# Layer 2 scan: decay exponentials one step ahead of the tile's ReLUs, tile pieces over three steps, bank loaded in two parts

### Which function is being tuned?

```python
# attention part of layer 2: selective scan
delta = jax.nn.softplus(dt_lo @ W_dt + dt_bias)
A = -jnp.exp(A_log)
def step(h, inp):
    dt_t, B_t, C_t, u_t = inp
    dA = jnp.exp(dt_t[..., None] * A)
    h = h * dA + (dt_t * u_t)[..., None] * B_t[:, None, :]
    y = jnp.einsum('bdn,bn->bd', h, C_t)
    return (h, y)
...
# feed-forward part of layer 2: per selected bank
h = jax.nn.relu(jnp.einsum('bsd,edh->bseh', tensor, W1) + b1)
y = jnp.einsum('bseh,ehm->bsem', h, W2) + b2
```

### What does the change do?

On ScalarE the exponentials of step g+1 are taken in step g, ahead of that step's ReLUs, and the head work is done one step later, behind the exponentials. A tile's pieces lie in three successive steps (transpose; hidden; output) instead of two, and TensorE's order inside a step becomes output, hidden, sums, transpose. The transpose goes to the PSUM bank of the output (`SMALL`) instead of that of the hidden matmuls (`WORK`). The tile's rows, the first part of the bank (W1, b1) and its second part (W2, b2) are three transfers with a semaphore pair each, each started when its own buffer part is free. Two steps of VectorE's head work move by one.

```diff
-FIRST = 5
+FIRST = 4
...
 # SyncE, load_tile(j)
-                    sp.dma_start(b.WB[:, j % 2, :], wf[bass.ds(bank, 1), :, :].rearrange("e p f -> p (e f)")).then_inc(tile_loaded[j % 2], 16)
-                    sp.dma_start(b.XR[:, j % 2, :], xs_mid[bass.ds(row, 128), :]).then_inc(tile_loaded[j % 2], 16)
+                    if j >= 2:
+                        sp.wait_ge(s.rows_ready, j - 1)
+                    sp.dma_start(b.XR[:, j % 2, :], xs_mid[bass.ds(row, 128), :]).then_inc(rows_loaded[j % 2], 16)
+                    matrices = wf[bass.ds(bank, 1), :, :].rearrange("e p f -> p (e f)")
+                    if j >= 2:
+                        sp.wait_ge(s.hid_done, 4 * (j - 1))
+                    sp.dma_start(b.WB[:, j % 2, 0:V2], matrices[:, 0:V2]).then_inc(first_loaded[j % 2], 16)
+                    if j >= 2:
+                        sp.wait_ge(s.out_ready, j - 1)
+                    sp.dma_start(b.WB[:, j % 2, V2:W2ROW], matrices[:, V2:W2ROW]).then_inc(second_loaded[j % 2], 16)
...
 # TensorE, tile_rows(j)
-                    pe.wait_ge(tile_loaded[j % 2], 32 * (j // 2 + 1))
-                    if j:
-                        pe.wait_ge(s.hid_done, 4 * j)
...
-                    nc.tensor.transpose(PB[:, WORK, 0:128], b.XR[:, j % 2, :], c.ident).then_inc(s.rows_ready, 1)
+                    pe.wait_ge(rows_loaded[j % 2], 16 * (j // 2 + 1))
+                    if j >= 2:
+                        pe.wait_ge(s.out_taken, j - 1)
...
+                    nc.tensor.transpose(PB[:, SMALL, 0:128], b.XR[:, j % 2, :], c.ident).then_inc(s.rows_ready, 1)
...
 # TensorE, tile_out(j)
+                    pe.wait_ge(second_loaded[j % 2], 16 * (j // 2 + 1))
+                    if j % SLOTS < SLOTS - 1:
+                        pe.wait_ge(s.rows_taken, j + 2)
...
 # TensorE, the steps
-                        if FIRST <= n < FIRST + SLOTS:
-                            tile_rows(j)
-                        if FIRST < n <= FIRST + SLOTS:
-                            tile_out(j - 1)
-                        if FIRST <= n < FIRST + SLOTS:
-                            tile_hidden(j)
+                        if FIRST + 2 <= n < FIRST + 2 + SLOTS:
+                            tile_out(j - 2)
+                        if FIRST + 1 <= n < FIRST + 1 + SLOTS:
+                            tile_hidden(j - 1)
                         if n == 1 and k:
                             add_states(k - 1, PAIRS // 2 - 1)
                         if n >= 3 and n % 2:
                             add_states(k, (n - 3) // 2)
+                        if FIRST <= n < FIRST + SLOTS:
+                            tile_rows(j)
...
 # ScalarE, the steps
+                decay(0)
                 for k in range(CHUNKS):
                     for n in range(PAIRS):
-                        decay(k, n)
                         j = SLOTS * k + n - FIRST
+                        if FIRST + 2 <= n < FIRST + 2 + SLOTS:
+                            tile_out(j - 2)
+                        if PAIRS * k + n + 1 < PAIRS * CHUNKS:
+                            decay(PAIRS * k + n + 1)
+                        if n and k + 1 < CHUNKS:
+                            head(k + 1, n - 1)
+                        if FIRST + 1 <= n < FIRST + 1 + SLOTS:
+                            tile_hidden(j - 1)
                         if FIRST <= n < FIRST + SLOTS:
                             tile_rows(j)
-                        if FIRST < n <= FIRST + SLOTS:
-                            tile_out(j - 1)
-                        if FIRST <= n < FIRST + SLOTS:
-                            tile_hidden(j)
-                        if k + 1 < CHUNKS:
-                            head(k + 1, n)
...
 # VectorE, head: the two parts of the softplus
-                    elif step == 11:
+                    elif step == 12:
...
-                    elif step == 12:
+                    elif step == 13:
```

More of the change, by code:

```diff
@@ L973, in layer2_route @@
         clear(nc, s, soft)
-MIX_SEMS = (LN_SEMS + LINKS + "xn_loaded0 xn_loaded1 xn_loaded2 s_stored tile_loaded0 tile_loaded1 tile_stored0 tile_stored1 rows_ready rows_taken hid_ready hid_done out_ready out_taken "
+MIX_SEMS = (LN_SEMS + LINKS + "xn_loaded0 xn_loaded1 xn_loaded2 s_stored rows_loaded0 rows_loaded1 first_loaded0 first_loaded1 second_loaded0 second_loaded1 tile_stored0 tile_stored1 rows_ready rows_taken hid_ready hid_done out_ready out_taken "
             "xm_ready xz_ready xi_copied z_copied conv_done silu_x xd_ready bc_copied dt_ready dt_raw dt_u dt_error dt_log delta_ready drive_ready "
@@ L992, in layer2_mix @@
         SO = c.S
-        xn_loaded, tile_loaded, tile_stored = (s.xn_loaded0, s.xn_loaded1, s.xn_loaded2), (s.tile_loaded0, s.tile_loaded1), (s.tile_stored0, s.tile_stored1)
-        B1 = 2 * HID2
-        B2 = B1 + 4
+        xn_loaded, tile_stored = (s.xn_loaded0, s.xn_loaded1, s.xn_loaded2), (s.tile_stored0, s.tile_stored1)
+        rows_loaded, first_loaded, second_loaded = (s.rows_loaded0, s.rows_loaded1), (s.first_loaded0, s.first_loaded1), (s.second_loaded0, s.second_loaded1)
+        B1 = HID2
+        V2 = B1 + 4
+        B2 = V2 + HID2
         PAIR0, WORK, SMALL, LANE, SUMS = 2, 5, 6, 7, 4
@@ L1023, in _ @@
                 for j in range(TILES):
-                    if j >= 2:
-                        sp.wait_ge(s.out_ready, j - 1)
                     load_tile(j)
@@ L1134, in tile_rows, with tile_hidden @@
                     k = j // SLOTS
-                    pe.wait_ge(tile_loaded[j % 2], 32 * (j // 2 + 1))
+                    pe.wait_ge(rows_loaded[j % 2], 16 * (j // 2 + 1))
+                    if j >= 2:
+                        pe.wait_ge(s.out_taken, j - 1)
+                    if j % SLOTS == 0 and k + 1 < CHUNKS:
+                        pe.wait_ge(s.xm_ready, k + 2)
+                    nc.tensor.transpose(PB[:, SMALL, 0:128], b.XR[:, j % 2, :], c.ident).then_inc(s.rows_ready, 1)
+                def tile_hidden(j):
+                    k = j // SLOTS
+                    pe.wait_ge(s.rows_taken, j + 1)
+                    pe.wait_ge(first_loaded[j % 2], 16 * (j // 2 + 1))
                     if j:
@@ L1139, in tile_rows @@
                         pe.wait_ge(s.s_added, k)
-                    nc.tensor.transpose(PB[:, WORK, 0:128], b.XR[:, j % 2, :], c.ident).then_inc(s.rows_ready, 1)
-                def tile_hidden(j):
-                    pe.wait_ge(s.rows_taken, j + 1)
                     for i in range(4):
@@ L1148, in tile_out @@
                 def tile_out(j):
-                    k = j // SLOTS
                     pe.wait_ge(s.hid_done, 4 * j + 4)
+                    pe.wait_ge(second_loaded[j % 2], 16 * (j // 2 + 1))
+                    if j % SLOTS < SLOTS - 1:
+                        pe.wait_ge(s.rows_taken, j + 2)
                     if j:
                         pe.wait_ge(s.out_taken, j)
-                    if j % SLOTS == 0 and k + 1 < CHUNKS:
-                        pe.wait_ge(s.xm_ready, k + 2)
                     for i in range(4):
-                        nc.tensor.matmul(PB[:, SMALL, 0:128], b.H[:, i, :], b.WB[:, j % 2, HID2 + i * 128:HID2 + (i + 1) * 128], start=i == 0, stop=False)
+                        nc.tensor.matmul(PB[:, SMALL, 0:128], b.H[:, i, :], b.WB[:, j % 2, V2 + i * 128:V2 + (i + 1) * 128], start=i == 0, stop=False)
                     nc.tensor.matmul(PB[:, SMALL, 0:128], c.ones[0:1, :], b.WB[0:1, j % 2, B2:B2 + 128], start=False, stop=True).then_inc(s.out_ready, 1)
@@ L1243, in head, with decay @@
                         nc.scalar.activation(b.CT[:, p, :], PB[:, LANE, :], ACT.Copy).then_inc(s.c_copied, 1)
-                def decay(k, n):
-                    g = PAIRS * k + n
-                    h, i, strip = place(n)
+                def decay(g):
+                    h, i, strip = place(g % PAIRS)
                     if g >= 2:
@@ L1261, in tile_rows @@
                         act.wait_ge(s.hid_ready, j)
-                    nc.scalar.activation(b.XT[:], PB[:, WORK, 0:128], ACT.Copy).then_inc(s.rows_taken, 1)
+                    nc.scalar.activation(b.XT[:], PB[:, SMALL, 0:128], ACT.Copy).then_inc(s.rows_taken, 1)
                 def tile_hidden(j):
@@ L2070, in layouts @@
     b2[:, 0] = i["L2_ffn_b2"]
-    w2f = np.concatenate([i["L2_ffn_W1"], i["L2_ffn_W2"].reshape(E2, 4, 128, D).transpose(0, 2, 1, 3).reshape(E2, 128, 512),
-                          i["L2_ffn_b1"].reshape(E2, 4, 128).transpose(0, 2, 1), b2], 2)
+    w2f = np.concatenate([i["L2_ffn_W1"], i["L2_ffn_b1"].reshape(E2, 4, 128).transpose(0, 2, 1),
+                          i["L2_ffn_W2"].reshape(E2, 4, 128, D).transpose(0, 2, 1, 3).reshape(E2, 128, 512), b2], 2)
     w3 = dict(q=head_pairs(i["L3_attn_Wq"]), k=head_pairs(i["L3_attn_Wk"]), v=i["L3_attn_Wv"], bv=rep(i["L3_attn_bv"]),
```

### What does the profiler show before the change?

The page is one execution under the profiler, slowest core; times in us unless marked ns, Lnnn a source line. Parts: engine busy times, 40 slices in busy tenths (PEclk is TensorE's granted clock), DMA queues, the critical chain, the costliest instruction groups (busy, mean ns, idle before and its releaser), DMA issues. The chain is left out here.

```text
span 4754.3 us, 51362 instructions
## 1 busy us (share of the span) xinstructions
PE 3385.2 (71%) x18378; PEld 1798.5 (38%) x18378; DVE 2565.2 (54%) x3680; ACT 1804.2 (38%) x3620; POOL 1275.9 (27%) x991
## 2 busy tenths in 40 slices
PE   6888888882357666666667868687686777868677
PEld 3444444441223333333333434343343433434343
DVE  3444444443645455555546656665565656656665
ACT  3333333332233343333323434344343443434344
POOL 0000000003412222322225334242442425334242
PEclk8888888885566676767677979888786887968888
DMA  1000000002211221111120000000000000000000
GB/s 81 7 7 7 7 7 7 7 7 89 74 33 49 66 64 50 60 53 47 54 68 1 5 8 5 8 2 6 5 5 8 5 8 1 5 8 5 8 2 6
DMA packets 70675, 111.70 MB, mean 23 GB/s; under 512 B 8640, under 2 KB 46016, under 8 KB 69952
## 3 DMA queue, kind: packets, MB, share of 16 engines
q1 hardware_dynamic: 65088, 97.85, 6.4%
q0 software_dynamic: 5376, 11.02, 0.9%
HBM read 82.09 MB, written 26.74 MB: 23 GB/s over the span
## 5 line engine op out<-in xcount | busy, mean ns | idle before, releaser
L1398 POOL TENSOR_TENSOR l_ST<-l_ST,l_CT 128x1024 f32<-128x1024 f32 x128 | 303.9, 2375 | 770.0 <-DVE l_ST L1343 770.0
L369 ACT ACTIVATE l_PT<-PB 128x512 f32<-128x512 f32 x512 | 277.9, 594 | 521.2 <-PE PB L280 521.2
L280 PE MATMUL PB<-l_QM,l_KP 32*128 32x256 f32 x2048 | 356.3, 476 | 131.7 <-DVE l_QM L418 76.0
L1094 PE MATMUL PB<-l_DL,consts 32*128 32x512 f32 x512 | 219.7, 938 | 311.3 <-ACT l_DA L1253 297.1
L1337 DVE TENSOR_TENSOR l_DB<-PB,l_BT 128x1024 f32<-128x1024 f32 x128 | 156.5, 1223 | 413.7 <-PE PB L1094 413.7
L407 DVE TENSOR_REDUCE keep_MXP<-PB 128x4 f32<-128x1024 f32 x256 | 301.3, 1218 | 109.8 <-PE PB L253 109.7
L280 PEld LDWEIGHTS PB<-l_QM,l_KP 32*128 32x128 f32 x2048 | 231.5, 233 | 246.6 <-ACT l_PT L369 98.0
L1343 DVE TENSOR_TENSOR_SCAN l_ST<-l_DA,l_DB 128x1024 f32<-128x1024 f32 x128 | 299.4, 2339 | 4.4
L1548 POOL TENSOR_TENSOR l_PT<-l_PT,l_PEN 128x512 f32<-128x512 f32 x168 | 213.4, 1292 | 157.9 <-ACT l_PT L369 157.9
L703 POOL MEMSET l_KV<- 128x4 f32 x8 | 0.8, 105 | 923.0 <-POOLq L109 923.0
L1812 POOL TENSOR_TENSOR l3f_SQ<-l3f_RW 128x512 f32<-128x512 f32 x128 | 147.1, 1149 | 312.7 <-ACT l3f_RW L1678 312.7
(11 more groups left out here) (414 smaller groups left out, 7327.6 us busy)
## 6 DMA issues: line engine op xcount, KB each, us to landing
l_WB<-in_w2f_dram SPq DMA_DIRECT2D x80, 578.0 KB, 3.4
l_XR<-xs_mid SPq DMA_DIRECT2D x80, 64.0 KB, 3.6
ys_mid<-l_YO SPq DMA_DIRECT2D x80, 64.0 KB, 3.4
s_mid<-keep_S SPq DMA_DIRECT2D x17, 256.0 KB, 2.0
w3fs<-in_w3f_dram SPq DMA_DIRECT2D x1, 3125.0 KB, 17.3
keep_XI<-in_x_dram SPq DMA_DIRECT2D x9, 256.0 KB, 3.2
x_mid<-keep_X SPq DMA_DIRECT2D x9, 256.0 KB, 3.2
keep_SI<-s_mid SPq DMA_DIRECT2D x9, 256.0 KB, 2.7
```

The source lines that it names most:

```text
L280: last = nc.tensor.matmul(PB[:, 4 + u % STBANKS, kt * SEQ:(kt + 1) * SEQ], b.KP[rows, a, i, k0:k0 + 128], b.QM[rows, n % 2, :], start=True ...
L369: nc.scalar.activation(b.PT[:, u % PSLOTS].rearrange("p k q -> p (k q)"), PB[:, 4 + u % STBANKS, :], ACT.Exp).then_inc(s.exp_done, 1)
L1094: return nc.tensor.matmul(PB[:, bank + e, :], c.rowsel[q:q + 32, i * 128:(i + 1) * 128], src[q:q + 32, k % 2, h, :], start=True, stop=True)
L1398: nc.gpsimd.tensor_tensor(b.ST[:, g % RING], b.ST[:, g % RING], b.CT[:, k % 2, :].unsqueeze(1).broadcast_to([128, 2, T]), ALU.mult).then_i ...
```

### How long did it take before?

| what | value |
|---|---|
| median of 3 runs | 4766.21 us (4755.93 to 4780.89) |
| the profiled execution's own time | 4755.87 us |
| span of the profile | 4754.3 us |
| busy over the span | PE 71%, DVE 54%, ACT 38%, POOL 27% |
| first to last scan of the stage (L1343) | 1364.4 to 2443.7 us |
| mean granted TensorE clock of the span | 0.788 |

### What was expected?

The prediction took TensorE to bound the stage: 746 us of work plus 115 us of stalls make about 861 us, 221 us less than 1082 us, giving 4545 us for the kernel, between 4475 and 4635 us.

### Faster or slower?

The edit saved 4.4% of the run time.

The changed kernel takes 4549.17 us (median of 4 runs, 4542.39 to 4590.9) against 4765.16 us before (median of 4 runs): a ratio of 0.9562, with a 95% interval of 0.9499 to 0.9624. The forecast was 4545 us.

What follows compares the result with a forecast made beforehand.

Steps and rivals of the forecast that it cites:

- Nothing in the exponentials needs those ReLUs; only ScalarE's order does.: ScalarE's list in the stage: exponentials stood behind ReLUs only by order; TensorE waited 296 us for the exponentials.
- The stage goes from 1082 us to about 861 us.: The stage of 128 steps: predicted to take about 861 us instead of 1082 us, 221 us less.
- The work of every engine stays the same.: All engines in the stage: work unchanged, TensorE 746 us, VectorE 601 us, ScalarE 417 us.
- TensorE's work stays at 746 us: TensorE, busiest engine of the stage: its 746 us of work was the main term of the predicted stage time.
- a few tens of us: Possible further gain if TensorE's mean granted clock of 0.72 rises with less idleness.
- The stalls that remain come to 115 us.: TensorE's stalls left in the stage after the change: estimated at 115 us, added to its 746 us.
- About 8 us in each of seven chunks: Part of the predicted stalls: long head work on ScalarE ahead of the ReLUs, about 8 us in each chunk.
- 0.5 us in the steps whose copy and exponentials outlast TensorE's rest.: Part of the predicted stalls: some 0.5 us where the output's copy and 1.28 us of exponentials outlast TensorE's rest.
- now stands ahead of the ReLUs: ScalarE's list after the change: long head work precedes the ReLUs, costing about 8 us in each of seven chunks.
- The softplus chain: Example of long head work on ScalarE: this chain alone made VectorE wait 40.9 us before the change.
- The smaller transfers: The three loads for a tile: priced at nothing, as each has a step or more before its use.
- The way to a slower kernel: Clock staying at 0.5: TensorE's work 1074 us, stage 1134 us, time 4818 us; slower by over 0.5% had chance 0.03.

### Why was the prediction right, and where two of its terms missed?

The time was right to 4 us, 4549 us measured against 4545 us forecast. The cause was right too, but two terms of the sum were mis-sized and cancelled, and that is luck.

The main cause of the measured outcome is that ScalarE's list no longer puts the exponentials of the next step behind the tile's four ReLUs and the head work (the preparation of the next chunk). TensorE may not spread the next step until those exponentials are done, and it waited 296 us for them in the stage; it now waits 14 us. With the exponentials moved ahead alone, in the old kernel, the time was 4564 us, a ratio of 0.956 to the kernel before, the same as for the whole change: the other parts of the change are not needed for the gain. With the whole change but the ReLUs ahead of the exponentials and of the head work again, it was 4690 us, a ratio of 0.981, so the place of the ReLUs matters in the changed kernel. How much is due to the ReLUs and how much to the head work no run separates. The timeline of the kernel before gives a hint: 232 of the 296 us fell in 79 steps where ReLUs stood ahead of the exponentials, and in 21 of these steps, with 118 us, over 1 us of head work stood there as well.

The steps of the prediction, one by one:

- "Nothing in the exponentials needs those ReLUs; only ScalarE's order does." Right. In the step shown from the timeline after, the next spread starts 0.71 us before the ReLUs end.
- The stage goes from 1082 us to about 861 us. Right: 863 us by the same kind of window.
- The work of every engine stays the same. Nearly so in instructions, but not in time: VectorE's busy time rose from 601 us to 636 us.
- TensorE's work stays at 746 us, and a rising clock would only add "a few tens of us" outside the sum. This term missed. The same 3232 records filled 675 us, 71 us less, as the mean granted clock rose from 0.72 to 0.77. That the clock rose because there was less idle time is argued from how the runs lie and from single gaps; no run changed the clock alone. TensorE was idle for 336 us of the stage before and 279 us with the ReLUs ahead again, both at 0.72; for 188 us in the changed kernel, at 0.77; and for 170 us with GpSimd's multiply on a quarter of the columns, at 0.82. The direction is the same throughout, but the idle share does not fix the clock: 22% and 21% of the stage go with 0.77 and 0.82. The granted clock around one gap is shown below.
- The stalls that remain come to 115 us. This term missed by about as much the other way: TensorE was idle for 188 us. The prediction named two parts.
  - About 8 us in each of seven chunks, 56 us, for ReLUs behind head work. Right: in each chunk the output matmuls wait 5.23 us behind the SiLUs and 2.77 us behind the first part of the softplus, 56 us in all.
  - 0.5 us in the steps whose copy and exponentials outlast TensorE's rest. The sum needs 59 us for it, but 80 steps with such a copy give only 40 us, so the two parts as named make 96 us and not 115 us. The wait for the exponentials came to 14 us.
  - Not in the estimate: 54 us in which TensorE's own head matmuls wait for ScalarE's pieces of the head work; before there was no such wait.
  - Not in the estimate: 60 us in which TensorE waits for VectorE, 30 us before; 39 us of it is the spreads waiting for VectorE's product, 14 us before. VectorE had been hidden behind a step of 8.45 us, and the step is now 6.7 us (863 us / 128). ScalarE's exponentials also wait 91 us for VectorE's scan, 9 us before, but that is ScalarE's time; at its spreads TensorE loses at most the 14 us by it.
- Head work on ScalarE "now stands ahead of the ReLUs" and costs something in each chunk. Right in kind and in size, as said. In the step with the SiLUs, the timeline of the changed kernel has two table loads and three activations before the ReLUs. The first row shows the same eight output matmuls in an earlier step, without a gap ahead of them:

```profile
1740.56 1.16 PE L1170 MATMUL PB<-l_WB,l_H 128*128 128x128 f32 x8
...
1748.56 1.28 ACT L1229 ACT_TABLE_LOAD   x1
1749.85 1.06 ACT L1229 ACTIVATE l_ZS<-l_ZS 128x1024 f32<-128x1024 f32 x1
...
1750.94 1.15 ACT L1232 ACTIVATE l_XC<-l_XC 128x512 f32<-128x512 f32 x2
...
1752.11 1.28 ACT L1233 ACT_TABLE_LOAD   x1
1753.41 1.14 ACT L1280 ACTIVATE l_H<-PB,l_WB 128x128 f32<-128x128 f32 x4
1754.42 0.29 ACT L1275 ACTIVATE l_XT<-PB 128x128 f32<-128x128 f32 x1
...
1754.97 2.04 PE L1170 MATMUL PB<-l_WB,l_H 128*128 128x128 f32 x8 [5.23 <-ACT l_XT L1275]
...
1785.19 2.05 PE L1170 MATMUL PB<-l_WB,l_H 128*128 128x128 f32 x8 [2.78 <-ACT l_XT L1275]
```

  TensorE's output matmuls stand for 5.23 us until the ReLUs and the copy behind this block are done, and what they run next is slow: those eight take 2.04 us, where the same eight take 1.16 us without the gap. The windows of these two stretches (window, length, the five engines, granted clock, DMA share, GB/s) show a granted clock of 0.50, the level of 1.2 GHz, behind the gap and of 1.00, 2.4 GHz, in the other:

```profile
1754.97:1761.50 6.53, 6.53 (x26) 4.23 (x26) 0.00 (x0) 2.57 (x7) 2.17 (x1) 0.50 0.41 112
1740.56:1744.10 3.54, 3.54 (x30) 2.38 (x26) 3.51 (x3) 1.94 (x5) 2.35 (x1) 1.00 0.41 102
```

  The Trainium skill, page "TensorE: Matmul & The Clock Gate", section "HAM oscillation — how this bites in real kernels", tells of gaps between matmuls after which the engine runs its next work at the lower rate. This trace agrees: after the 5.23 us gap the clock was 0.50.
- The softplus chain was the example given for the cost of the head work, by VectorE's wait for it. That wait shrank: VectorE waits 22 us for its first part, 41 us before. The cost to TensorE is the 2.77 us in each chunk at the output matmuls.
- The smaller transfers were priced at nothing. Right for the bank: with it in one transfer again the time was 4549 us. For the rows no run tests the transfer alone.
- The way to a slower kernel was a clock that stays at the lower level of 1.2 GHz through the denser stage. The clock moved the other way, from 0.72 to 0.77.

So a sum of 746 + 115 stood for a measured 675 + 188. The total was near because -71 us and +73 us cancelled, which the method doesn't deserve credit for.

### What carries over to other kernels?

Where an engine works through its list in order, look for an item that gates a busier engine and stands behind items that gate it only later; moving the exponentials ahead took 4.4% off the whole kernel, while regrouping the rest and splitting a transfer added nothing measurable to that. When several items move in a list, write down every engine that waits for each of them: in the full change, with the head work a step later, TensorE's head matmuls waited 54 us for ScalarE, and with the exponentials moved alone they did not wait for it. When the busiest engine's idle gaps close, price its work again at the clock it will then have, and price the engines next in line at the new, shorter step, since waits that were hidden come out. The two errors can cancel, as here, so judge a sum term by term and not by its total.

### What did the runs show of the hardware?

VectorE's scan all but stands still while GpSimd multiplies. The timeline of the changed kernel, VectorE and GpSimd:

```profile
1740.89 1.20 DVE L1352 TENSOR_TENSOR l_DB<-PB,l_BT 128x1024 f32<-128x1024 f32 x1
1741.06 2.35 POOL L1413 TENSOR_TENSOR l_ST<-l_ST,l_CT 128x1024 f32<-128x1024 f32 x1 [5.67 <-DVE l_ST L1358]
...
1742.13 3.43 DVE L1358 TENSOR_TENSOR_SCAN l_ST<-l_DA,l_DB 128x1024 f32<-128x1024 f32 x1
...
1745.64 2.35 POOL L1413 TENSOR_TENSOR l_ST<-l_ST,l_CT 128x1024 f32<-128x1024 f32 x1 [2.23 <-DVE l_ST L1358]
...
1747.02 3.12 DVE L1358 TENSOR_TENSOR_SCAN l_ST<-l_DA,l_DB 128x1024 f32<-128x1024 f32 x1
```

The first multiply ends at 1743.41, 1.28 us into the scan that began at 1742.13; that scan takes 3.43 us, 1.14 us more than the 2.29 us of a free one. The second overlaps its scan by 0.97 us, and the scan takes 3.12 us, 0.83 us more. The product before the first scan lies almost wholly under the multiply and takes 1.20 us, no longer than the others. The product has one input from PSUM, the scan has both from SBUF. The Trainium skill, page "GPSIMD Engine Reference", section "1. Specifications", says that GpSimd shares its SBUF interfaces with VectorE and names VectorE instructions with two SBUF inputs among those it contends with; the scans and products here agree.

It goes the other way too. With only the exponentials moved ahead, in the old kernel, a GpSimd multiply started while a scan was running:

```profile
1463.30 4.34 POOL L1388 TENSOR_TENSOR l_DU<-l_DL,l_XC 128x1024 f32<-128x1024 f32 x1
```

```profile
1462.05 3.43 DVE L1345 TENSOR_TENSOR_SCAN l_ST<-l_DA,l_DB 128x1024 f32<-128x1024 f32 x1
```

The multiply took 4.34 us (the median of the eight of this line is 4.33 us), where the same multiply takes 2.33 to 2.34 us in the changed kernel. The scan's extra 1.14 us is accounted for by an earlier multiply that ran until 1463.33, 1.28 us into it.

A shorter step brought the two engines' work together more often: 53 of the 128 scans were longer than 2.31 us after, 7 before, and all 128 took 338.8 us after and 299.4 us before. With the multiply cut to a quarter of its columns (three quarters of the product left out) they took 293.3 us, and the kernel 4490 us instead of 4549 us. How much of those 60 us is the contention alone stays open.
